# Bundled first load, a later mean square and a last feed-forward product in two parts, in a conditioned transformer block

## The chip, the cores and the metric

The kernel runs on all 8 cores of one Trainium2 chip, in two dies of four. Each core computes 4 of the 32 batches and no core talks to another. The time is device microseconds of the slowest core. Each core has TensorE (PE, matmuls; PEld is its weight load), VectorE (DVE), ScalarE (ACT), GpSimd (POOL) and SyncE (SP, which here only issues DMAs). ACT can issue DMAs too.

## The reference, cut to what is computed

For each batch of 128 tokens with 128 features and 16 heads of 8: a self attention on conditioned inputs, a second attention to a side sequence, a gate, and a gated feed-forward, all in float32.

```
x = rmsnorm(tokens, attn_norm_w)
scale, shift = split(modulation @ film_w.T + film_b)
x = x * (1 + 0.1 * tanh(scale)) + shift
q, k, v = split(x @ qkv_w.T + qkv_b);  q, k = rope(q), rope(k)
tokens = tokens + masked_attn(q, k, v, valid) @ out_w.T + out_b
query, src = rmsnorm(tokens, sq_norm_w), rmsnorm(seq_tokens, s_norm_w)
cq, ck, cv = query @ wq.T + bq, src @ wk.T + bk, src @ wv.T + bv
update = (masked_attn(cq, ck, cv, svalid) @ mha_out_w.T + mha_out_b) * valid_rows
tokens = tokens + sigmoid([tokens, update] @ gate_w.T + gate_b) * update
g, val = split(rmsnorm(tokens, ffn_norm_w) @ gu_w.T + gu_b)
out = tokens + (silu(g) * val) @ down_w.T + down_b
```

## The kernel before

Features lie on the 128 partitions and tokens run along the row, except where a softmax or a norm needs tokens on the partitions. Every engine has its own program, written out by hand in `build`; semaphores order them, and nothing is reordered by a planner. PSUM has eight banks: `ps_a` and `ps_b` (two each) for attention scores, `ps_o` for the weighted values, `ps_g` (G0, G1, G2) for everything else. `take` gives a product the less recently used of G0 and G1 unless a bank is named, and waits until its last readers are done with it; `taken` waits for all (or the first few) readers of a product.

**Start (lines 513 to 531 on SP, 660 on ACT).** SP issues `x_in` (two of the four batches, 128 KB), the FiLM weights (part of `we`, 128 KB) and `eye` (a unit matrix, 64 KB). It waits for `x_in`, then issues the q/k weights (256 KB) and the rotation tables `turns` (128 KB); it waits for the FiLM weights, then issues the other half of `x_in`, the value weights and, after another wait, the rest. ACT issues `col` (28 columns of biases, norm weights, the condition and 0/1 picks, 14 KB) and then the mask: one row of 512 bytes for each core, read for each of the 128 partitions.

**From the first loads to the first scores.** ACT squares `x_in` row by row (line 664) and takes the mean (741); GpSimd copies `pick` out of `col` (617), then takes the root (545); VectorE scales (`x_n`, 935). TensorE runs 8 warm-up matmuls whose result nobody reads (232), the FiLM product (240), transposes `x_n` with `eye` (247), runs 3 more warm-ups, then `rotated(0)` and `rotated(1)`: the q and k projections of batches 0 and 1, four 128x128 products each (256; each float32 product stands as two rows in the trace), and 2 more warm-ups. ACT writes `xm`, the conditioned input (671). VectorE rotates (848), ACT and VectorE spread q over heads (`by_head`, 685 and 857). Burst 0 follows.

**Bursts.** `burst(k)` is a stretch of TensorE work for one half of an attention of one batch: score products whose row maxima VectorE reduces (301, 319, 862), and the scores again, transposed and with the maxima subtracted (311, 325), which ACT exponentiates (`probs`, 697). Both go in four head steps h = 0 to 3. Odd bursts 5, 7, 9 and 11 carry a passenger: after h = 1, `mean_square` (370) takes the mean of `sq2`, the squares that ACT has made of the batch's new tokens (712); ACT (708) and GpSimd (541) make a root of it, `turn_root` (376) spreads it, and `norm2` feeds the query product of the second attention (267, key `cq`).

**End.** For each batch `hidden_units` makes `g` and `val` in one bank each (395, 399), ACT takes a tanh of `g` (732), VectorE `hidden_1` (911) and `hidden_2` (917), each over 512 columns; `down` (413) multiplies the four 128-column blocks of `hid` and sums them in PSUM; `keep_result` (922) adds the residual and SP stores it. Batch 3 is the last, and behind its `hidden_2` nothing else is left to do.

## Time and profile before

| | us |
|---|---|
| median of 2 runs | 88.16 (87.98 to 88.34) |
| the profiled execution | 88.23 |
| its span, slowest core (core 1) | 86.5 |
| spans of the 8 cores | 85.3 to 86.5 |
| busy: PE, PEld, DVE, ACT, POOL | 77.3, 59.7, 52.5, 45.3, 28.7 |

The span runs from the first to the last instruction of a core. Busy times are sums over the span; what a part of the span is worth is read from the waits in that part.

### The profile page before, as it was taken

Reading aid. Unit: us, or ns where it says so; the run is one execution under the profiler, and the core shown is the slowest. Engines: PE = TensorE matmul, PEld = TensorE weight load, DVE = VectorE, ACT = ScalarE, POOL = GpSimd, SP = SyncE. Lnnn points to the kernel's source line nnn. Section 1 sums busy time; section 2 is a strip of 40 time slices with the busy share of each in tenths; the row PEclk is TensorE's granted clock in tenths of the full one; section 3 lists DMA queues with packets and bytes.
Section 4 is the critical chain, followed back from the end, with each engine's and each line's share of the span. In section 5 each row is a group of like instructions: output and inputs, shape, how many; then the busy total and the mean of one; then the engine's idle time right before and its main releaser. Section 6 shows DMA issues by size and latency. Waiting matters only on the chain.

```text
span 86.5 us, 2711 instructions; the slowest of 8 cores (85.3 to 86.5 us)
## 1 busy us (share of the span) xinstructions
PE 77.3 (89%) x1111; PEld 59.7 (69%) x1111; DVE 52.5 (61%) x132; ACT 45.3 (52%) x116; POOL 28.7 (33%) x63
## 2 busy tenths in 40 slices
PE   3936999799989999999999999798899999999970
PEld 1305696588958658868667567666786779889950
DVE  4514259899567477577777666677711677648340
ACT  2701818657798873772572572873728835521200
POOL 7840042756900225524524624604201300340000
DMA  0428299810000000000000000000000000100111
GB/s 9 117 26 265 55 284 136 327 78 8 4 8 0 4 8 0 0 8 0 0 0 8 0 4 8 0 0 8 0 0 0 8 0 0 30 0 8 30 30 30
DMA packets 2484, 3.24 MB, mean 37 GB/s; under 512 B 412, under 2 KB 1820, under 8 KB 2472
## 3 DMA queue, kind: packets, MB, share of 16 engines
q1 hardware_dynamic: 2184, 2.99, 12.1%
q10 hardware_dynamic: 288, 0.08, 0.9%
q8 instruction: 9, 0.15, 0.7%
q14 instruction: 3, 0.02, 0.1%
HBM read 2.80 MB, written 0.26 MB: 35 GB/s over the span
## 4 chain that ended last, share of the span: by engine, by line
PE 68%; ACT 12%; DMA 7%; issue 5%; DVE 4%; SPq 1%; DVEq 0%
PE ps_a L319 10%; ACT probs L697 8%; DMA eye<-tables 7%; PE ps_o L349 7%; PE ps_g L256 6%; PE ps_b L325 5%; PE ps_g L399 4%; PE ps_g L319 4%; PE ps_g L267 4%; PE ps_a L301 3%; PE ps_g L413 3%; PE ps_b L399 2%; PE ps_g L262 2%; PE ps_b L232 2%; PE ps_b L311 2%
## 5 line engine op out<-in xcount | busy, mean ns | idle before, releaser
L697 ACT ACTIVATE probs<-ps_b 128x512 f32<-128x512 f32 x30 | 16.7, 596 | 12.2 <-PE ps_b L325 12.2
L325 PE MATMUL ps_b<-by_head,keys 32*128 32x128 f32 x240 | 17.7, 274 | 0.0
L862 DVE TENSOR_REDUCE top<-ps_a 128x4 f32<-128x512 f32 x21 | 13.9, 684 | 5.8 <-PE ps_a L319 3.2
L319 PE MATMUL ps_a<-keys,by_head 32*128 32x128 f32 x168 | 17.0, 275 | 0.0
L325 PEld LDWEIGHTS ps_b<-by_head,keys 32*128 32x128 f32 x240 | 16.2, 186 | 0.0
L319 PEld LDWEIGHTS ps_a<-keys,by_head 32*128 32x128 f32 x168 | 15.7, 186 | 0.2
L349 PE MATMUL ps_o<-probs,v_pad 128*32 128x128 f32 x256 | 10.3, 279 | 0.7 <-ACT probs L697 0.2
L541 POOL TENSOR_TENSOR rt<-ms,minus_half 128x1 f32<-128x1 f32 x8 | 4.4, 552 | 18.4 <-ACT ms L708 18.4
L319 PE MATMUL ps_g<-keys,by_head 32*128 32x128 f32 x72 | 10.1, 274 | 0.0
L319 PEld LDWEIGHTS ps_g<-keys,by_head 32*128 32x128 f32 x72 | 9.3, 186 | 0.1
L349 PEld LDWEIGHTS ps_o<-probs,v_pad 128*32 128x32 f32 x256 | 6.0, 109 | 2.9 <-ACT probs L697 1.8
L591 POOL TENSOR_TENSOR by_head<-cross_q,col 128x512 f32<-128x512 f32 x4 | 4.5, 1128 | 10.0 <-ACT cross_q L690 10.0
L862 DVE TENSOR_REDUCE top<-ps_g 128x4 f32<-128x512 f32 x9 | 6.2, 686 | 2.4 <-PE ps_a L319 2.4
L311 PE MATMUL ps_b<-top_t,ones_mask 32*128 32x512 bf16 x30 | 7.2, 385 | 0.4
L232 PE MATMUL ps_b<-warm 128*128 128x512 bf16 x13 | 5.8, 606 | 1.3 <-POOL warm L609 1.3
L256 PE MATMUL ps_g<-xm,we 128*128 128x128 f32 x32 | 5.9, 353 | 0.6 <-ACT xm L671 0.6
L256 PEld LDWEIGHTS ps_g<-xm,we 128*128 128x128 f32 x32 | 5.6, 261 | 1.3 <-issue 1.2
L870 DVE STREAM_TRANSPOSE turned<-ps_o 128x256 f32<-128x256 f32 x8 | 3.6, 450 | 4.4 <-PE ps_o L349 4.4
L301 PE MATMUL ps_a<-ones_mask,pick 32*128 32x512 bf16 x21 | 6.1, 383 | 0.1
L703 ACT ACTIVATE top_t<-ps_g 128x512 bf16<-128x512 bf16 x8 | 4.8, 603 | 1.1 <-PE ps_g L334 1.1
L605 POOL CAST top_part<-top 128x16 bf16<-128x16 f32 x8 | 2.0, 253 | 9.1 <-DVE top L862 8.7
L545 POOL TENSOR_TENSOR rt<-ms,minus_half 128x2 f32<-128x2 f32 (+1 forms) x3 | 2.4, 813 | 6.8 <-ACT ms L741 6.0
(174 smaller groups left out, 162.0 us busy)
## 6 DMA issues: line engine op xcount, KB each, us to landing
wl<-w_late SPq DMA_DIRECT2D x1, 960.0 KB, 6.9
x_in<-x_tok SPq DMA_DIRECT2D x2, 128.0 KB, 3.0
we<-w_early SPq DMA_DIRECT2D x1, 256.0 KB, 5.4
s_in<-side_tok SPq DMA_DIRECT2D x1, 256.0 KB, 3.2
wm<-w_mid SPq DMA_DIRECT2D x1, 256.0 KB, 3.9
x_t<-x_feat SPq DMA_DIRECT2D x1, 256.0 KB, 4.1
out<-result SPq DMA_DIRECT2D x4, 64.0 KB, 1.6
we<-w_early SPq DMA_DIRECT2D x1, 128.0 KB, 5.1
```

The source lines that it names most:

```text
L232: pe.matmul(ps_b[k % 2][:, :], warm[:, 0:128], warm[:, :], start=True, stop=True)
L256: mm = pe.matmul(to[:, of(i)], we[:, w, :], xm[:, of(b)], start=True, stop=True)
L301: pe.matmul(bank_of_a(n, j)[:, :].rearrange("q (h k) -> q h k", h=HT), pick[rows, :], ones_mask[rows, of(b)].unsqueeze(1).to_broadcast([QU ...
L311: pe.matmul(bank_of_b(n, j)[:, :], ones_mask[rows, of(b)], top_t[rows, n % 2, :], start=True, stop=False)
L319: mm = pe.matmul(bank_of_a(n, j)[:, of(h)], by_head[ph][rows, b, h, :], keys[ph][rows, of(b)], start=False, stop=h == HT - 1)
L325: mm = pe.matmul(bank_of_b(n, j)[:, of(h)], keys[ph][rows, of(b)], by_head[ph][rows, b, h, :], start=False, stop=h == HT - 1)
L349: mm = pe.matmul(ps_o[32 * c:32 * c + 32, u * 256:(u + 1) * 256].rearrange("p (b r q) -> p r b q", r=2, q=32)[:, r], v_pad[ph][:, b, at:at ...
L399: mm = pe.matmul(to[:, of(j)], wl[:, at + j, :], norm3[:, of(b)], start=False, stop=j == CH - 1)
L591: pool.tensor_tensor(by_head[CROSS][:, b, :, :], cross_q[:, of(b)].unsqueeze(1).to_broadcast([D, HT, S]), col[:, C_HEAD:C_HEAD + HT].unsqu ...
L697: act.activation(probs[:, n % 2, j * HT * S:(j + 1) * HT * S], bank_of_b(n, j)[:, :], ACT.Exp, scale=SCALE).then_inc(exp_done, 1)
L703: act.activation(top_t[:, n % 2, :], src[:, :].bitcast(BF16)[:, 0:HT * S], ACT.Copy).then_inc(taken_sem(("top", n)), 1)
L862: dve.tensor_reduce(top[:, n, HT * j:HT * (j + 1)], bank_of_a(n, j)[:, :].rearrange("p (h k) -> p h k", h=HT), AX.X, ALU.max, negate=True) ...
```

## The change

Four things change.

- The FiLM weights, `eye` and `col` become one tensor `first` (412 columns of float32, 206 KB), packed on the host and loaded by one DMA on SP behind `x_in`. All that read `col` or `eye` now waits for `first`. ACT issues only the mask. The warm-ups become 6, then 1 between the FiLM product and the transpose, 2 ahead of `rotated(0)`, 3 behind `rotated(1)`. GpSimd adds batch 0's rotated key ahead of the root for the second half of `x`.
- `mean_square` moves from head step 2 to head step 3 of its burst.
- The query product of the second attention goes into the bank that held the root, so the later products of G0 and G1 swap places.
- For batch 3, `hidden_2` is two instructions of 256 columns, and `down` waits for the first before its first block and for the second before its third.

```diff
--- before.py
+++ after.py
@@ -43,7 +43,8 @@
-W_FILM, W_Q, W_QS, W_K, W_KS, W_V, N_EARLY = 0, 2, 3, 4, 5, 6, 7
+W_Q, W_QS, W_K, W_KS, W_V, N_EARLY = 0, 1, 2, 3, 4, 5
+F_FILM, F_EYE, F_COL = 0, 2 * D, 3 * D
...
-WARM_0, WARM_1, WARM_2 = 8, 3, 2
-I_EYE, I_COS, I_SIN = 0, 1, 2
+N_FIRST = F_COL + N_C
+WARM_0, WARM_1, WARM_2, WARM_3 = 6, 1, 2, 3
...
-        eye = sb("eye", [128, 128])
+        first = sb("first", [D, N_FIRST])
+        film_w, eye, col = first[:, F_FILM:F_EYE], first[:, F_EYE:F_COL], first[:, F_COL:]
         turns = sb("turns", [D, 2, S])
-        col = sb("col", [D, N_C])
...
+        def parts_of(b):
+
+            return [slice(0, CH * S)] if b < NB - 1 else [slice(i * CH * S // 2, (i + 1) * CH * S // 2) for i in range(2)]
...
@@ film() @@
-                pe.wait_ge(wf_s, 16)
-                pe.wait_ge(col_s, 16)
+                pe.wait_ge(first_s, 16)
...
-                    mm = pe.matmul(to[:, n * NB:(n + 1) * NB], we[:, W_FILM + n, :], col[:, C_COND:C_COND + NB],
+                    mm = pe.matmul(to[:, n * NB:(n + 1) * NB], film_w[:, of(n)], col[:, C_COND:C_COND + NB],
...
@@ burst() @@
-                    if h == 2 and squares_of is not None:
+                    if h == HT - 1 and squares_of is not None:
...
@@ hidden_units(), down() @@
+                readers *= 2 if b == NB - 1 and half == 1 else 1
...
-                taken(pe, ("val", b))
+                taken(pe, ("val", b), 1)
                 for j in range(CH):
+                    if b == NB - 1 and j == CH // 2:
+                        taken(pe, ("val", b))
...
@@ start of TensorE's program @@
             warm_up(WARM_0)
             film()
-            pe.wait_ge(eye_s, 16)
+            warm_up(WARM_1)
             pe.wait_ge(x_normed, 1)
             turn(("xm", 0), x_n, 0, PB, PB)
-            warm_up(WARM_1)
+            warm_up(WARM_2)
             rotated(0, G2)
             rotated(1, G0)
-            warm_up(WARM_2)
+            warm_up(WARM_3)
...
-                        dense(("cq", n), wm[:, W_CQ, :], norm2[:, of(n)])
+                        dense(("cq", n), wm[:, W_CQ, :], norm2[:, of(n)], 1, held_at[("r2", n)][0])
...
@@ sync @@
             sp.dma_start(x_in[:, 0:PB, :], x_tok[:, 0:PB, :]).then_inc(x_in_s[0], 16)
-            sp.dma_start(we[:, W_FILM:W_Q, :], w_early[:, W_FILM:W_Q, :]).then_inc(wf_s, 16)
-            sp.dma_start(eye[:, :], tables[:, I_EYE, :]).then_inc(eye_s, 16)
+            sp.dma_start(first[:, :], firsts).then_inc(first_s, 16)
             sp.wait_ge(x_in_s[0], 16)
             sp.dma_start(we[:, W_Q:W_V, :], w_early[:, W_Q:W_V, :]).then_inc(we_s, 16)
-            sp.dma_start(turns[:, :, :], tables[:, I_COS:I_SIN + 1, :]).then_inc(turns_s, 16)
-            sp.wait_ge(wf_s, 16)
+            sp.dma_start(turns[:, :, :], tables).then_inc(turns_s, 16)
+            sp.wait_ge(first_s, 16)
             sp.dma_start(x_in[:, PB:, :], x_tok[:, PB:, :]).then_inc(x_in_s[1], 16)
...
@@ gpsimd @@
-            pool.wait_ge(col_s, 16)
+            pool.wait_ge(first_s, 16)
             pool.tensor_copy(pick[:, :], col[:, C_PICK:C_PICK + 1].to_broadcast([128, 128])).then_inc(pick_set, 1)
...
             pool.wait_ge(pads_set, 5)
+            add_turned(0, (1,))
             pool.wait_ge(mean_set[0], PAIRS)
             root(0, slice(PB, NB))
             pool.wait_ge(root_set[0], PAIRS)
-            add_turned(0, (1,))
             add_turned(1)
...
@@ scalar @@
-            act.dma_start(col[:, :], cols).then_inc(col_s, 16)
-            act.dma_start(mask_u8[:, :], mask.to_broadcast([128, T])).then_inc(mask_s, 16)
...
+            act.dma_start(mask_u8[:, :], mask.to_broadcast([128, T])).then_inc(mask_s, 16)
             act.wait_ge(x_in_s[0], 16)
...
@@ hidden_2() on VectorE @@
-                dve.tensor_tensor(hid[:, b, :], src[:, :], hid[:, b, :], ALU.mult).then_inc(taken_sem(("val", b)), 1)
+                for part in parts_of(b):
+                    dve.tensor_tensor(hid[:, b, part], src[:, part], hid[:, b, part], ALU.mult
+                                      ).then_inc(taken_sem(("val", b)), 1)
...
@@ kernel(), on the host @@
-            "cols": np.ascontiguousarray(np.concatenate(
-                [np.stack(columns, axis=1), given["cond_1024"][own].T, picks.astype(np.float32),
+            "firsts": np.ascontiguousarray(np.concatenate(
+                [*(w.T for w in film_w), np.eye(D, dtype=np.float32), np.stack(columns, axis=1), given["cond_1024"][own].T, picks.astype(np.float32),
                  np.stack([qkv_b[2][kept], in_b[2][kept]], axis=1)], axis=1)),
```

How TensorE's program starts, before the change (`warm` is the warm-up tile, `xm` the conditioned input, `eye` the unit matrix):

```order
L232 MATMUL ps_b<-warm 128x512 x8
L240 MATMUL ps_g<-col,we 128x4 x2
L247 MATMUL ps_g<-eye,x_n 128x128 x2
L232 MATMUL ps_b<-warm 128x512 x3
L256 MATMUL ps_g<-xm,we 128x128 x8
L232 MATMUL ps_b<-warm 128x512 x2
L301 MATMUL ps_a<-ones_mask,pick 128x512 x2
```

And of the changed kernel, the same place:

```order
L237 MATMUL ps_b<-warm 128x512 x6
L244 MATMUL ps_g<-first 128x4 x2
L237 MATMUL ps_b<-warm 128x512
L251 MATMUL ps_g<-first,x_n 128x128 x2
L237 MATMUL ps_b<-warm 128x512 x2
L260 MATMUL ps_g<-xm,we 128x128 x8
L237 MATMUL ps_b<-warm 128x512 x3
L305 MATMUL ps_a<-ones_mask,pick 128x512 x2
```

The FiLM product and the transpose now read the same tensor, one warm-up stands between them, two instead of three between the transpose and the projections, and three instead of two ahead of burst 0.

GpSimd's program at its start, before, with the semaphores that each instruction waits for (`rt` is a root, `ms` a mean):

```order
L615 MEMSET v_pad 128x1664
L617 CAST pick<-col 128x128 [waits cols_loaded]
L545 ISA
L545 TENSOR_TENSOR rt<-ms,minus_half 128x2 [waits mean0_set,consts_set]
...
L545 TENSOR_TENSOR rt<-ms,minus_half 128x2 [waits mean0_set,pads_set]
L579 TENSOR_TENSOR keys<-keys,sined_k 128x128 [waits bank2_emptied,root0_set]
```

And of the changed kernel:

```order
L621 MEMSET v_pad 128x1664
L623 CAST pick<-first 128x128 [waits first_loaded]
L551 ISA
L551 TENSOR_TENSOR rt<-ms,minus_half 128x2 [waits mean0_set,consts_set]
...
L585 TENSOR_TENSOR keys<-keys,sined_k 128x128 [waits bank2_emptied,pads_set]
L551 TENSOR_TENSOR rt<-ms,minus_half 128x2 [waits mean0_set]
```

The copy of `pick` stands where it stood, ahead of the first root, and waits for another load; the second root and the key sum have changed places.

TensorE's burst 5, before (`sq` are the squares; each pair of rows L319 and L325 is one head step):

```order
L311 MATMUL ps_b<-top_t,ones_mask 128x512 x2
L319 MATMUL ps_a<-keys,by_head 128x128 x2
L325 MATMUL ps_b<-by_head,keys 128x128 x2
L319 MATMUL ps_a<-keys,by_head 128x128 x2
L325 MATMUL ps_b<-by_head,keys 128x128 x2
L370 MATMUL ps_g<-mean_col,sq 128x1
L319 MATMUL ps_a<-keys,by_head 128x128 x2
L325 MATMUL ps_b<-by_head,keys 128x128 x2
L319 MATMUL ps_a<-keys,by_head 128x128 x2
L325 MATMUL ps_b<-by_head,keys 128x128 x2
```

And of the changed kernel:

```order
L315 MATMUL ps_b<-top_t,ones_mask 128x512 x2
L323 MATMUL ps_a<-keys,by_head 128x128 x2
L329 MATMUL ps_b<-by_head,keys 128x128 x2
L323 MATMUL ps_a<-keys,by_head 128x128 x2
L329 MATMUL ps_b<-by_head,keys 128x128 x2
L323 MATMUL ps_a<-keys,by_head 128x128 x2
L329 MATMUL ps_b<-by_head,keys 128x128 x2
L374 MATMUL ps_g<-mean_col,sq 128x1
L323 MATMUL ps_a<-keys,by_head 128x128 x2
L329 MATMUL ps_b<-by_head,keys 128x128 x2
```

The mean square has moved behind the third of the four head steps.

## Rows read from the trace of the kernel before

**Rows 1.** The page's first line, of the slowest core.

```profile
span 86.5 us, 2711 instructions; the slowest of 8 cores (85.3 to 86.5 us)
```

**Rows 2.** Chain of work that ended last, core 1: start us, us, what.

```profile
0.74 0.38 SPq L514
1.18 0.42 SPq L515
1.65 6.45 DMA eye<-tables
8.14 0.69 PE ps_g L247 x2
8.83 1.28 PE ps_b L232 x3
10.11 3.41 PE ps_g L256 x16
13.53 0.56 PE ps_b L232 x2
```

**Rows 3.** Timeline of core 5: start us, us, engine, line, operation, idle before.

```profile
7.14 0.69 PE L247 MATMUL ps_g<-eye,x_n 128*128 128x128 f32 x2 [0.93 <-DMA eye<-tables]
...
13.01 0.39 PE L301 MATMUL ps_a<-ones_mask,pick 32*128 32x512 bf16 x2 [1.04 <-ACT by_head L685]
```

**Rows 4.** Timeline of core 1, its first 15 us.

```profile
1.17 0.45 ACTq L661 DMA_DIRECT2D mask_u<-mask  x1
...
3.33 0.33 SPq L518 DMA_DIRECT2D we<-w_early  x1
...
3.79 0.29 POOL L617 CAST pick<-col 128x128 bf16<-128x128 f32 x1
...
4.58 0.72 POOL L545 TENSOR_TENSOR rt<-ms,minus_half 128x2 f32<-128x2 f32 x1 [0.50 <-ACT ms L741]
...
5.33 0.43 DVE L935 TENSOR_TENSOR x_n<-x_in,rt 128x256 f32<-128x256 f32 x1 [1.83 <-POOL rt L545]
...
6.32 1.01 PE L240 MATMUL ps_g<-col,we 128*128 128x4 f32 x4 [1.41 <-DMA we<-w_early]
...
14.19 0.39 PE L301 MATMUL ps_a<-ones_mask,pick 32*128 32x512 bf16 x2
```

**Rows 5.** DMA issues, core 1: queue, count, size, median us from issue to landing.

```profile
we<-w_early SPq DMA_DIRECT2D x1, 256.0 KB, 5.4
...
mask_u<-mask ACTq DMA_DIRECT2D x1, 64.0 KB, 6.3
eye<-tables SPq DMA_DIRECT2D x1, 64.0 KB, 6.5
```

**Rows 6.** Stretches of core 1: busy by engine, then PEclk, DMA share, GB/s.

```profile
2.00:3.00 1.00, 1.00 (x4) 0.31 (x3) 0.89 (x2) 0.94 (x1) 0.94 (x4) 1.00 0.72 202
3.00:6.50 3.50, 2.09 (x6) 0.64 (x5) 0.92 (x2) 1.00 (x5) 2.15 (x7) 1.00 0.27 36
6.50:9.00 2.50, 1.68 (x7) 1.32 (x8) 1.20 (x5) 0.31 (x2) 0.00 (x0) 1.00 0.83 252
```

**Rows 7.** Timeline of core 1 around the mean square of burst 7.

```profile
35.74 0.31 ACT L712 ACTIVATE sq<-t 128x128 f32<-128x128 f32 x1 [0.41 <-DVE t L887]
...
35.97 0.27 PE L325 MATMUL ps_b<-by_head,keys 32*128 32x128 f32 x2
...
36.17 0.38 PE L370 MATMUL ps_g<-mean_col,sq 128*128 128x1 f32 x2
...
36.93 0.56 POOL L541 TENSOR_TENSOR rt<-ms,minus_half 128x1 f32<-128x1 f32 x1 [0.81 <-ACT ms L708]
...
38.05 0.32 PE L376 MATMUL ps_g<-eye,rt 128*128 128x128 f32 x1
```

**Rows 8.** Chain of work that ended last, core 1, its end.

```profile
82.18 0.70 DVE hid L917
...
83.02 1.14 PE ps_g L413 x8
```

More of the change, by code:

```diff
@@ L65, in wait, with build @@
         eng.wait_ge(sem, value)
-def build(nc, x_tok, x_feat, side_tok, mask, tables, cols, w_early, w_mid, w_late, gu_rows, out):
+def build(nc, x_tok, x_feat, side_tok, mask, tables, firsts, w_early, w_mid, w_late, gu_rows, out):
     with ExitStack() as ctx:
@@ L134, in build @@
         x_in_s = [sem(f"x{p}_loaded") for p in range(PAIRS)]
-        s_in_s, x_t_s, mask_s, eye_s, turns_s, col_s, wf_s, we_s, wv_s, wm_s, wl_s, gu_s = (sem(n) for n in (
-            "side_loaded", "x_feat_loaded", "mask_loaded", "eye_loaded", "turns_loaded", "cols_loaded", "film_loaded",
+        s_in_s, x_t_s, mask_s, first_s, turns_s, we_s, wv_s, wm_s, wl_s, gu_s = (sem(n) for n in (
+            "side_loaded", "x_feat_loaded", "mask_loaded", "first_loaded", "turns_loaded",
             "early_loaded", "values_loaded", "mid_loaded", "late_loaded", "gu_rows_loaded"))
@@ L942, in _ @@
             dve.wait_ge(film_set, 1)
-            dve.wait_ge(col_s, 16)
+            dve.wait_ge(first_s, 16)
             dve.tensor_scalar(film_mul[:, :], film_th[:, :], col[:, C_ANW:C_ANW + 1], None, ALU.mult
@@ L1030, in position_tables @@
     return np.ascontiguousarray(np.stack(
-        [np.eye(128, dtype=np.float32), np.tile(cos_rows, (H, 1)), np.tile(sin_rows, (H, 1))], axis=1),
+        [np.tile(cos_rows, (H, 1)), np.tile(sin_rows, (H, 1))], axis=1),
         np.float32)
@@ L1057 @@
         "tables": position_tables(),
-        "w_early": turned(*film_w, qkv_w[0], qkv_w[0][swapped], qkv_w[1], qkv_w[1][swapped], qkv_w[2]),
+        "w_early": turned(qkv_w[0], qkv_w[0][swapped], qkv_w[1], qkv_w[1][swapped], qkv_w[2]),
         "w_mid": turned(given["out_w"][:, kept], *in_w),
@@ L1088 @@
                            kind="ExternalInput").ap()
-            for name in ("x_tok", "x_feat", "side_tok", "mask", "tables", "cols", "w_early", "w_mid", "w_late",
+            for name in ("x_tok", "x_feat", "side_tok", "mask", "tables", "firsts", "w_early", "w_mid", "w_late",
                          "gu_rows")]
```

## The prediction

> **What bounds the kernel now.** The profiled execution took 88.23 us, of which the slowest core's span is 86.5 [rows 1]; 1.73 us lie outside the span. The median of the two timed runs is 88.16, so the sum below, made against 88.23, also stands for the median.
>
> I read first the chain of work that ended last, in order of time [rows 2]. It starts on SP: two loads are issued, then `eye` is issued at 1.65 and lands 6.45 later, at 8.10. Only then can TensorE transpose the first half of `x` (0.69), run three warm-up matmuls (1.28, 0.43 each), and project batches 0 and 1 (16 rows in 3.41, 0.213 each, so 1.70 for batch 0's eight). Batch 0's rotation and heads follow, and burst 0 starts at 14.19 [rows 4]: 14.19 - 10.11 - 1.70 = 2.38 after batch 0's projection.
>
> Then I compared cores. Core 5 is one of the two shortest, at the page's lower end [rows 1]: there `eye` arrives at 7.14 and burst 0 starts at 13.01 [rows 3], so 72.29 of its 85.3 us lie behind that point. On core 1 it is 86.5 - 14.19 = 72.31. From burst 0 on all cores take the same time; what differs is when the first loads land. **Whatever moves burst 0 on the slowest core moves the result one for one.**
>
> Third, why `eye` is so late. `x_in` (128 KB, issued at 0.74) has landed by 3.33, when SP, which waits for it, issues the q/k weights [rows 2, 4]. `eye`, 64 KB, takes 6.5, and the mask, 64 KB, takes 6.3 [rows 5]. The stretches tell when [rows 6]: 202 GB/s in 2 to 3 us, 36 GB/s in 3 to 6.5, with the DMA engines 27% busy, then 252 GB/s. The slow stretch ends shortly before the mask lands (1.17 + 6.3 = 7.5). The mask is the only load there whose 128 destination rows all read one source row. I take the mask for what holds up its neighbours; nothing in these rows proves it.
>
> **The change, part by part.**
>
> *Loads.* `cols` leaves the ACT queue, so the mask is issued at 0.74 instead of 1.17, at the same moment as `x_in`. The film weights, `eye` and `cols` become one load, `first`, of 412 columns (128 x 1,648 B = 206 KB), issued where the film load is now, at 1.18 [rows 2]. Call its landing F. What waits for F now:
> - TensorE's film product, and behind it (in order) the transpose;
> - GpSimd's `pick` copy. Before, it waited for `cols` alone and ran at 3.79; the root for the first half of `x` is queued behind it, at 4.58 [rows 4]. In the new order `pick` still stands ahead of that root, so the root can't start before F + 0.3.
>
> The new chain from F: `pick` 0.29, root 0.72, `x_n` 0.43 [rows 4], and about 0.13 for four handovers, makes F + 1.57 before the transpose may start. TensorE's own work ahead of it is shorter: film product 1.01 [rows 4] plus one warm-up 0.43 = F + 1.44. Then transpose 0.69, two warm-ups 0.85, batch 0's projection 1.70, and 2.38 to burst 0: **burst 0 at F + 7.19**. The first half of `xm` runs on ACT beside the two warm-ups; the chain now passes through three of them and not through `xm` [rows 2], so it doesn't bind. The break-even on core 1 is F = 14.19 - 7.19 = 7.00: `first` has to land 1.1 us before `eye` does now. Fewer warm-ups ahead (6 for 8) cost nothing directly, as they end before F either way.
>
> This is at the lower of TensorE's two levels, 1.2 GHz (0.213 us a row), which core 1 shows through the whole projection although the granted clock reads 1.00 [rows 2, 6]. Behind it the two warm-ups take 0.56, 0.28 each: the clock has risen. They end at 14.09, 0.10 before burst 0, so they bind about as much as the heads do. A third costs between 0 (if the clock rises earlier, the heads bind) and 0.43 (at the low level); I take **+0.1**.
>
> Bounds of F. From below: like `x_in`, 2.6 us after its issue, plus the 78 KB more at 202 GB/s (0.4) [rows 6]: 1.18 + 3.0 = 4.2. From above: where `eye` lands now, 8.10, as `first` is the load behind `x_in`'s 128 KB as `eye` is behind film's, plus 142 KB more at 252 GB/s (0.56): 8.7. I take 7.4, nearest to the mask's row: issued 0.43 earlier it lands at about 7.0, and `eye` landed 0.6 behind it; I take 0.4, since there are fewer pieces ahead of it. Burst 0 then starts at 14.6: **+0.4**.
>
> `x_in` now shares its engines with the mask from the start. If it lands like the 128 KB film load, which had the mask beside it and took 5.1 (6.32 - 1.18, [rows 2, 4]), it lands at 5.9 instead of 3.33; `x_n` needs 5.76 - 3.33 = 2.43 from there, so 8.3 against F + 1.5 = 8.9: hidden behind `first`. Here a rule speaks against the change. The Trainium skill, "DMA: Bandwidth & Descriptors", section "Issuing engines are not separate DMA queues", says that loads issued from ACT and SP run on the same 16 engines and interleave. By that rule moving the mask to the head of ACT's queue doesn't take it out of `x_in`'s way but puts it there; a reader who thinks of separate queues would book the mask's 0.43 as a gain.
>
> The q/k weights are issued when `x_in` has landed; they take 5.4 now from 3.33, through the slow stretch [rows 4, 5]. Issued at 5.9 and taking `x_in`'s 2.6 plus 128 KB more at 252 GB/s (0.5) [rows 6], they land near 9.0, before the projection at F + 3.1.
>
> *GpSimd's order.* Batch 0's key sum moves ahead of the second root. The second root was done early and its consumer comes after batch 0's heads: 0.
>
> *Late mean square.* In four bursts TensorE takes the mean of squares after the third head step instead of the second. Now it starts 0.12 after ACT's square ends (36.05 to 36.17), while the row before it started at 35.97 and rows follow each other by 0.11 [rows 7]: it waits 0.09. One step later (two rows, 0.22) nothing is waited for. The four bursts read alike: 4 x 0.10 = **-0.4**, on the chain, since ACT's exponentials wait for the burst's end. From below 0, from above 0.5. The mean comes out 0.1 later; its root ends at 37.49 and is used at 38.05 [rows 7], so 0.5 covers it.
>
> *Query product in the root's bank.* The bank is empty when it is taken: it was waited for anyway. 0.
>
> *Last batch in two parts.* Now the product takes 0.70, 0.14 pass, and eight rows take 1.14 [rows 8]. A half is 128 x 256; the nearest row, `x_n` of that size, takes 0.43 [rows 4]. TensorE starts after 0.43 + 0.14, and by the time its first four rows end (0.57 later) the second half is there (0.86 + 0.14 = 1.00 < 1.14). End after 0.57 + 1.14 = 1.71 against 1.98: **-0.27**; if the second wait breaks the pipeline once more by 0.14, -0.13.
>
> Sum: 88.23 + 0.4 + 0.1 - 0.4 - 0.27 = 88.06, so **88.1**.
>
> **The rivals.**
> - *The slow stretch shrinks (86.9).* If the mask slows the others only while its first packets run, starting it earlier empties the engines earlier, and `first`, one piece in place of three, lands at 6.2: burst 0 at 13.4, -0.8. For it: the stretch has a clear end [rows 6]. Against: it moves by 0.43 at most. 88.23 - 0.8 + 0.1 - 0.67 = 86.86.
> - *The bundle lands as `x_in` does, at 4.2 (86.3).* Then `x_n` (5.76) and film are ready early, and the q/k weights are late next: 3.33 + 5.4 = 8.73 instead of 10.11 for the projection, -1.4, so 88.23 - 1.4 + 0.1 - 0.67 = 86.26. Against: 36 GB/s up to 6.5. The Trainium skill, "DMA: Bandwidth & Descriptors", section "Rules for kernel authors", favours this: many small transfers are to be coalesced into one. Its fit for one transfer (2.0 us plus bytes over 436 GB/s, for GpSimd-issued ones) would give 2.5 us, an estimate from that page, and F = 3.7; `eye`'s 6.5 for 64 KB disagrees.
> - *`x_in` is starved (89.1, slower than before).* If the mask's packets go in turn with `x_in`'s to the end, `x_in` lands with the mask near 7.0 and `first` behind it at 8.4: burst 0 at 15.6, +1.4, 88.23 + 1.4 + 0.1 - 0.67 = 89.06. For it: the film load's 5.1 beside the mask. It decides from F = 7.6, where the front's loss eats the other gains (7.00 + 0.67 - 0.1).
> - *The later parts do nothing (88.7).* If the waits only move elsewhere, 88.23 + 0.5.
>
> **How the numbers follow.** Forecast (F between 6.8 and 7.9; 87.4 to 88.6) 0.50; stretch shrinks 0.20; `x_in` starved 0.17; bundle early 0.08; no later gain 0.05. The range 86.6 to 89.2 leaves out the early bundle and the far end of the starved case, under 0.2. About 2% (1.76 us) is what a measurement can tell from no change. Faster than that (under 86.4) needs the early bundle and a piece of the first rival: 0.08; slower (over 89.9) would need F above 9.2, beyond the upper bound: 0.04; within, 0.88.
>
> **What would show it.** ACT's first square well after 3.33 and the stretch of some 40 GB/s from about 2 us on; `pick` at F, the first root right behind it, `x_n` 1.5 after F, burst 0 at F + 7.2. In the four bursts L374 starts 0.11 behind the row before it. At the end two halves of about 0.43, and the last product starting 0.27 earlier. The prediction is wrong if `x_in` still lands by 3.5, or if F is under 6.8 or over 7.9 on the slowest core.

## The result and the profile after

The changed kernel takes 88.65 us (median) against 88.25 for the kernel before on the same chip: 1.0049 times its time, 95% interval 1.0032 to 1.0065. That is within 2%, as forecast, but it is 0.4 us slower where 0.1 us faster was forecast. Some executions of these kernels ran at a lower granted clock and took longer, among them eight of the twelve with the mask later (89.4 to 93.7 us) and the profiled one with two products apart (there only cores at a clock of 0.98 or more are read); every ratio leaves them out. The profiled execution took 88.52 us against 88.23, with this first line of the page, which answers to [rows 1]:

```profile
span 86.7 us, 2706 instructions; the slowest of 8 cores (85.4 to 86.7 us)
```

**The front.** Timeline of core 3, the slowest: the moment `x_in` and `first` are seen to have landed, where [rows 4] had 3.33 and 6.32.

```profile
5.78 0.31 ACT L668 ACTIVATE junk<-x_in 128x128 bf16<-128x128 f32 x1 [3.32 <-DMA x_in<-x_tok]
...
7.37 1.02 PE L244 MATMUL ps_g<-first 128*128 128x4 f32 x4 [3.31 <-DMA first<-firsts]
```

`x_in` comes 2.45 later than before and `first` at F = 7.37. The chain of work that ended last goes on from there (start us, us, what); it answers to [rows 2].

```profile
7.38 0.13 POOL pick L623
...
7.72 0.73 POOL rt L551
8.47 0.44 DVE x_n L942
8.95 0.69 PE ps_g L251 x2
9.64 0.85 PE ps_b L237 x2
10.49 1.93 PE ps_g L260 x8
...
13.93 0.70 ACT by_head L689 x2
...
14.77 0.39 PE ps_a L305 x2
```

`pick`, root and `x_n` now stand one behind the other after F; the transpose starts at F + 1.58. Burst 0 starts at 14.77, 0.58 later than on the slowest core before.

The projection's eight rows of batch 0 take 1.93 on this chain, where they were booked at 1.70. The timeline of the same core shows what the chain leaves out:

```profile
9.76 0.81 ACT L675 ACTIVATE xm<-ps_g,film 128x128 f32<-128x128 f32 x2 [1.06 <-PE ps_g L251]
...
10.33 3.46 PEld L260 LDWEIGHTS ps_g<-xm,we 128*128 128x128 f32 x16 [0.75 <-DMA we<-w_early]
10.36 3.62 PE L260 MATMUL ps_g<-xm,we 128*128 128x128 f32 x16
```

The first of the two `xm` instructions takes 0.46 and ends at 10.22; only then are the first weights loaded (10.33). The q/k weights, which the row names, had landed at 9.66 (5.77 + 3.89). So TensorE starts the projection 0.07 later than its warm-ups' pace would let it (the second one started at 9.86 and a warm-up takes 0.43), and the first row is followed by the second after 0.34 in place of 0.21. Before, the first weights were loaded 0.38 ahead of their row, which took 0.21. On all eight cores of the changed kernel the first row takes 0.34 or 0.35. With the 0.07 that is 0.20 of the 0.23 that came on top: `xm` binds.

The loads (queue, count, size, us from issue to landing), beside [rows 5]:

```profile
we<-w_early SPq DMA_DIRECT2D x1, 256.0 KB, 3.9
first<-firsts SPq DMA_DIRECT2D x1, 206.0 KB, 6.2
mask_u<-mask ACTq DMA_DIRECT2D x1, 64.0 KB, 6.0
```

And the stretches of core 3, with the columns of [rows 6] (the last two are the DMA engines' busy share and GB/s):

```profile
2.00:3.00 1.00, 1.00 (x4) 0.30 (x3) 0.89 (x2) 0.46 (x1) 0.94 (x4) 1.00 0.65 69
...
5.00:6.00 1.00, 0.00 (x0) 0.00 (x0) 0.00 (x0) 0.22 (x2) 0.00 (x0) 1.00 0.22 33
6.00:7.00 1.00, 0.00 (x0) 0.00 (x0) 0.00 (x0) 0.77 (x5) 0.00 (x0) 1.00 0.74 213
```

Before, the stretch from 2 to 3 us ran at 202 GB/s, and only then came the slow stretch. Now it is slow from the start: the mask begins at the same moment as `x_in`, and both crawl.

**Behind burst 0.** From burst 0 to the end of the span it is 86.7 - 14.77 = 71.93 on core 3, against 72.31 on core 1 before; over all cores the figures are 71.91 to 72.03 and 72.17 to 72.31, on average 0.29 less. The end of the timeline shows where (start us, us, engine, line, operation); it answers to [rows 8].

```profile
82.74 0.76 DVE L923 TENSOR_TENSOR hid<-ps_a,hid 128x256 f32<-128x256 f32 x2
...
83.31 1.13 PE L420 MATMUL ps_g<-hid,wl 128*128 128x128 f32 x8
```

From the product's start to the end of the last eight rows it is 82.74 to 84.44, 1.70 for 1.98 before. That is the whole gain behind burst 0, so the late mean square gave nothing. Burst 7, beside [rows 7] (PEld rows are weight loads):

```profile
36.32 0.31 ACT L716 ACTIVATE sq<-t 128x128 f32<-128x128 f32 x1 [0.41 <-DVE t L892]
...
36.66 0.19 PEld L329 LDWEIGHTS ps_b<-by_head,keys 32*128 32x128 f32 x2
...
36.77 0.27 PE L329 MATMUL ps_b<-by_head,keys 32*128 32x128 f32 x2
36.97 0.30 PEld L374 LDWEIGHTS ps_g<-mean_col,sq 128*128 128x128 f32 x2
36.98 0.38 PE L374 MATMUL ps_g<-mean_col,sq 128*128 128x1 f32 x2
...
37.29 0.37 PE L323 MATMUL ps_a<-keys,by_head 32*128 32x128 f32 x1
```

ACT's square ends at 36.63, 0.35 ahead of the mean square, so nothing is waited for now. Yet the gap to the score row ahead of it is 0.21 (36.77 to 36.98), as large as the 0.20 of before (35.97 to 36.17). It is 0.20 in each of the four bursts on each of the eight cores of either kernel, whether the squares have been ready for 0.09 to 0.12, as before, or for 0.31 to 0.35, as now.

### The profile page after: what moved, and what is told of

Read it like the earlier page. It is cut to its first block, busy times and chain, and to the rows that moved or that the text cites. A ratio compares the mean times of both kernels' runs of the same rounds, so it can differ in the third digit from the quotient of the medians.

```text
span 86.7 us, 2706 instructions; the slowest of 8 cores (85.4 to 86.7 us)
## 1 busy us (share of the span) xinstructions
PE 76.6 (88%) x1110; PEld 59.2 (68%) x1110; DVE 52.6 (61%) x133; ACT 45.4 (52%) x116; POOL 28.9 (33%) x63
## 4 chain that ended last, share of the span: by engine, by line
PE 67%; ACT 12%; issue 10%; POOL 5%; DVE 4%; POOLq 0%
PE ps_a L323 10%; ACT probs L701 8%; PE ps_o L353 6%; PE ps_b L329 5%; PE ps_g L260 5%; PE ps_g L404 4%; PE ps_g L323 4%; PE ps_g L271 4%; PE ps_a L305 3%; PE ps_g L420 3%; PE ps_b L404 2%; PE ps_g L266 2%; PE ps_a L404 2%; PE ps_b L315 2%; PE ps_g L251 2%
## 5 line engine op out<-in xcount | busy, mean ns | idle before, releaser
L597 POOL TENSOR_TENSOR by_head<-cross_q,first 128x512 f32<-128x512 f32 x4 | 4.5, 1126 | 9.2 <-ACT cross_q L694 9.2
L237 PE MATMUL ps_b<-warm 128*128 128x512 bf16 x12 | 5.2, 564 | 1.3 <-POOL warm L615 1.3
L404 PEld LDWEIGHTS ps_g<-norm,wl 128*128 128x128 f32 x32 | 4.2, 192 | 0.1
```

The source lines that it names most:

```text
L237: pe.matmul(ps_b[k % 2][:, :], warm[:, 0:128], warm[:, :], start=True, stop=True)
L404: mm = pe.matmul(to[:, of(j)], wl[:, at + j, :], norm3[:, of(b)], start=False, stop=j == CH - 1)
L597: pool.tensor_tensor(by_head[CROSS][:, b, :, :], cross_q[:, of(b)].unsqueeze(1).to_broadcast([D, HT, S]), col[:, C_HEAD:C_HEAD + HT].unsqu ...
```

## The experiments: the loads

Two theories for the lost 0.4. One: the mask, whose 128 rows are all read from one row of 512 bytes, holds up whatever is loaded beside it, and the change put it beside `x_in`. The other: the bundle itself, one load of 206 KB in place of three small ones.

**The load part alone.** The kernel after with the other three edits undone; what is left of the change is the bundle, the mask's place, the warm-ups and GpSimd's order.

```diff
-                    if h == HT - 1 and squares_of is not None:
+                    if h == 2 and squares_of is not None:
...
-                        dense(("cq", n), wm[:, W_CQ, :], norm2[:, of(n)], 1, held_at[("r2", n)][0])
+                        dense(("cq", n), wm[:, W_CQ, :], norm2[:, of(n)])
...  (and hidden_2 of batch 3 in one part again)
```

> The load part alone (one bundled load, mask at the head of ACT's queue, warm-ups, order of GpSimd), with the mean square, the query product's bank and the last product as before. My theory: the whole loss is here, because the mask now runs beside x_in and because pick, and behind it the first root, wait for the bundle. The changed kernel gained 0.27 at its end and nothing in the bursts, so this one should be 0.3 slower than the changed kernel, 88.9 against 88.25 before, a ratio of 1.007 to 1.009. Rival: the loss comes from the moved mean square or the swapped banks, and this one is at 88.2 to 88.4.

Measured: 88.65 us, ratio 1.0064 [1.0031, 1.0097]. The loss lies in this part: +0.56 by this ratio, a little under what was expected. Burst 0 starts at 14.54 on its slowest core, whose granted clock was 0.50 from 9 to 12 us, and at 14.49 on the next slowest, at full granted clock, against 14.19 in [rows 4].

**The mask ahead of `col`.** The kernel before, its three loads apart, with the mask issued first on ACT and `col` behind it.

```diff
-            act.dma_start(col[:, :], cols).then_inc(col_s, 16)
             act.dma_start(mask_u8[:, :], mask.to_broadcast([128, T])).then_inc(mask_s, 16)
+            act.dma_start(col[:, :], cols).then_inc(col_s, 16)
```

> The kernel before with one change: ACT issues the mask ahead of cols, so it starts at 0.74 beside x_in, as in the kernel after; the three loads stay apart. It separates the two parts of the load change. If the mask's earlier start is what delays the first loads, x_in lands at 5 to 6 here too (3.0 to 3.3 before), cols becomes late as well, and burst 0 lies at or behind that of before: ratio 1.00 to 1.02. If bundling three loads into one is what costs, x_in may be late but eye lands about 0.4 earlier (the mask is done earlier): ratio 0.995 to 1.00.

Measured: 88.89 us, ratio 1.0071 [1.0045, 1.0097]. Timeline of its slowest core, core 1:

```profile
0.73 0.41 ACTq L660 DMA_DIRECT2D mask_u<-mask  x1
...
5.64 0.31 ACT L664 ACTIVATE junk<-x_in 128x128 bf16<-128x128 f32 x1 [2.71 <-DMA x_in<-x_tok]
...
7.00 0.29 POOL L617 CAST pick<-col 128x128 bf16<-128x128 f32 x1 [3.15 <-DMA col<-cols]
...
7.08 0.99 PE L240 MATMUL ps_g<-col,we 128*128 128x4 f32 x4 [2.17 <-DMA col<-cols]
...
14.67 0.39 PE L301 MATMUL ps_a<-ones_mask,pick 32*128 32x512 bf16 x2
```

`x_in` lands at 5.64 in place of 3.33, `col` (14 KB) at 7.0 in place of 3.8, and burst 0 starts at 14.67. Swapping these two lines alone costs as much as the whole load change, so no bundle is needed for the loss. The swap moves two loads: the mask starts 0.44 earlier and `col` 0.43 later, behind it. `x_in`, issued at the same moment as before, shows what the mask's earlier start does. Burst 0 waits for `col`: `pick` starts when it lands, root and `x_n` follow, and the transpose starts 1.57 behind the film product, as in the kernel after. How much of the loss the late `x_in` would make by itself, this run does not tell.

**The mask as 128 rows in memory.** The host writes the row 128 times, and the load reads 128 different rows of the same size. It was done to the kernel after and to the kernel before.

```diff
-            act.dma_start(mask_u8[:, :], mask.to_broadcast([128, T])).then_inc(mask_s, 16)
+            act.dma_start(mask_u8[:, :], mask).then_inc(mask_s, 16)
...
-            "mask": np.ascontiguousarray(given["mask_BxS_bk0"][own].reshape(1, T)),
+            "mask": np.repeat(np.ascontiguousarray(given["mask_BxS_bk0"][own].reshape(1, T)), 128, axis=0),
```

> The changed kernel with the mask row repeated 128 times by the host in the mask's input, so that each partition reads a row of its own; same bytes, same queue, same moment. Theory: 128 reads of one 512-byte row are what holds up the engines between 2 and 6 us. Then x_in lands near 3.3 instead of 5.1 to 6.1, the bundle near 4.5 to 5.5, burst 0 on the slowest core starts near 12 instead of 14.77, and the time is 85.5 to 86.5. Rival (any 64 KB beside x_in does the same, since both queues share the engines): x_in still lands after 4.5 and the time stays within 0.4 of the changed kernel.

> The kernel before with the mask row repeated 128 times by the host, nothing else. Theory: eye lands near 4.5 to 5 instead of 8.10, the first half of x_n at 5.76 binds next, burst 0 near 11.9 instead of 14.19 and the time 85.7 to 86.3. Rival: eye is late because it is the third of small loads, each with its own fixed cost; then it stays near 7.5 to 8 and the time within 0.4 of 88.25.

Measured: 86.17 us, ratio 0.9763 [0.9726, 0.9800], on the kernel after; 86.16 us, 0.9778 [0.9745, 0.9811], on the kernel before. Loads and two stretches of the first (core 6):

```profile
first<-firsts SPq DMA_DIRECT2D x1, 206.0 KB, 3.9
mask_u<-mask ACTq DMA_DIRECT2D x1, 64.0 KB, 2.9
```

```profile
2.00:3.00 1.00, 1.00 (x4) 0.30 (x2) 0.89 (x2) 0.45 (x1) 0.94 (x4) 1.00 0.82 222
3.00:4.00 1.00, 1.00 (x3) 0.15 (x1) 0.50 (x1) 0.49 (x3) 0.85 (x1) 1.00 0.65 172
```

The mask's 64 KB, in 144 DMA packets as in the kernel after, take 2.9 instead of 6.0, `first` 3.9 instead of 6.2, and from 2 to 4 us the engines move 222 and 172 GB/s where they moved 69 and 58. The same bytes from different rows are worth 2.0 to 2.5 us in either kernel: that the reads of one row hold the others up is shown. The two kernels then take the same (86.17 and 86.16), though the first also has the 0.27 of the last product. With nothing in its way the front of the change so gains nothing that these two runs can show: by ratios and medians it is 0.1 to 0.3 behind, by burst 0 on the slowest cores 0.24 ahead (12.15 and 12.39), and either interval is about 0.3 wide to each side. In the kernel before, the q/k weights (3.23, 4.68 to land) become the last to arrive; in the kernel after, the film product and the root behind F.

**The mask later.** The kernel after, still with one row read 128 times, issued behind the mean of `x`'s first half.

```diff
-            act.dma_start(mask_u8[:, :], mask.to_broadcast([128, T])).then_inc(mask_s, 16)
...
             mean_of_x(0)
+            act.dma_start(mask_u8[:, :], mask.to_broadcast([128, T])).then_inc(mask_s, 16)
```

> The kernel after with one move: ACT issues the mask's load behind the mean of x's first half instead of at the head of its queue, with the same 128 reads of the one row. If those reads are what holds up the loads beside them, x_in lands at 3.2 to 3.5 and the bundle near 5, as in the run with the mask written out, and the slow stretch moves to about 4.7 to 9; the q/k weights then stand in it and become late: burst 0 between 12.2 and 13.6, time 86.2 to 87.7. If the slow start has another cause (the first loads of a program are slow whatever they are), x_in still lands at 5 to 6 and the time stays at 88.6.

Measured: ratio 0.9963 [0.9923, 1.0003], which is 87.8 us for 88.09, just above what was expected, with an interval that just holds no change. `x_in` lands at 2.9 to 3.2 and `first` at 3.85 to 5.2 over the cores, so the slow start was the mask's doing. What is late next stands on VectorE, on the slowest core:

```profile
9.81 0.69 DVE L956 TENSOR_REDUCE padded<-mask_u 128x4 f32<-128x512 uint8 x1 [3.72 <-DMA mask_u<-mask]
...
10.87 0.35 DVE L853 SCALAR_TENSOR_TENSOR keys<-ps_g,first,turns 128x128 f32<-128x128 f32 x1
```

The mask takes 5.8 from its issue at 4.01 and is there at 9.81. Batch 0's rotation is queued behind its reduction on VectorE, so burst 0 starts at 13.19 although the transpose ran at 5.67. Of burst 0's delay 1.6 is gone (14.77 before the move); the rest of the price of these reads is paid here.

**The root ahead of `pick`.** In the kernel after, GpSimd takes the first root before it copies `pick`, so that it doesn't stand behind F.

```diff
-            pool.wait_ge(first_s, 16)
-            pool.tensor_copy(pick[:, :], col[:, C_PICK:C_PICK + 1].to_broadcast([128, 128])).then_inc(pick_set, 1)
             pool.wait_ge(consts_set, 3)
             pool.wait_ge(mean_set[0], 1)
             root(0, slice(0, PB))
+            pool.wait_ge(first_s, 16)
+            pool.tensor_copy(pick[:, :], col[:, C_PICK:C_PICK + 1].to_broadcast([128, 128])).then_inc(pick_set, 1)
```

> The kernel after with one move: GpSimd takes the first root ahead of the pick copy, so it no longer stands behind the landing of the bundle (F). In the kernel after x_n comes at F + 1.1 and the transpose at F + 1.58, which is pick 0.29, root 0.72, x_n 0.42 and handovers. With the root first, the root runs when x_in has landed (5.8 + 1.1 = 6.9 on the slowest core), x_n is done by 8.1, and TensorE's own film product and one warm-up bind at F + 1.44. Expected: the transpose at F + 1.44, 0.14 earlier, ratio to before 1.002 to 1.004 instead of 1.005. Rival: the transpose is bound by x_in, not by F; then nothing changes (1.005).

Measured: ratio 1.0051 [1.0027, 1.0075]. The interval holds the expected 1.002 to 1.004 as well as the rival's 1.005; the traces tell the two apart. On the slowest core (4) the rival held. There `first` is there at 6.64, but the root comes later:

```profile
7.25 0.72 POOL L551 TENSOR_TENSOR rt<-ms,minus_half 128x2 f32<-128x2 f32 x1 [3.40 <-ACT ms L745]
```

There `x_in` landed at 6.0, and square, mean, root and `x_n` need 2.5 from it: the transpose starts at 8.55, F + 1.91. On the next slowest, core 7, `first` is there at 7.11, and the transpose starts at F + 1.42, as was expected. Both loads are late, and taking one of two late inputs off the chain leaves the other.

## The experiments: mean square and last product

Two theories for the mean square. Mine on record: it waits 0.09 for ACT's square, so one step later that is gone. The other, formed on the trace after: its gaps are the price of going from 32-row products, four of which stand side by side, to a 128-row one and back, and no place in the burst changes that.

**The late mean square alone, and the last product alone**, each in the kernel before.

```diff
-                    if h == 2 and squares_of is not None:
+                    if h == HT - 1 and squares_of is not None:
```

> The kernel before with the mean square moved to the last head step and nothing else. My prediction booked -0.4 us (ratio 0.9955). Theory now: the 0.2 us between the last 32-row score matmul and the 128-row mean square is there whether or not the squares are ready, so nothing was waited for: ratio 0.999 to 1.001. A third view, that it costs something because the mean comes 0.2 later: 1.002 or more.

Measured: 88.07 us, ratio 1.0002 [0.9977, 1.0027]. No effect, where 0.4 us would be 0.9955.

```diff
-                dve.tensor_tensor(hid[:, b, :], src[:, :], hid[:, b, :], ALU.mult).then_inc(taken_sem(("val", b)), 1)
+                for part in parts_of(b):
+                    dve.tensor_tensor(hid[:, b, part], src[:, part], hid[:, b, part], ALU.mult
+                                      ).then_inc(taken_sem(("val", b)), 1)
...
-                taken(pe, ("val", b))
+                taken(pe, ("val", b), 1)
                 for j in range(CH):
+                    if b == NB - 1 and j == CH // 2:
+                        taken(pe, ("val", b))
```

> The kernel before with the last batch's feed-forward product in two halves and nothing else. The two traces read -0.27 us there (1.98 to 1.71 from the product's start to the end of the last eight rows). If that is the whole effect: ratio 0.996 to 0.998 (0.27 / 88.2 = 0.3%). Rival: the late mean square and the tail each give a part that the other hides; then this run gives 0.999 or more.

Measured: 87.78 us, ratio 0.9959 [0.9929, 0.9988]: -0.36 with an interval that holds -0.27. From burst 0 to the end it is 71.95 to 72.03 on its cores, on average 0.27 less than before.

**One more 128-row product, beside the mean square or apart from it.** In the kernel before, a product of `eye` and the column of 1/D goes into the same bank and is overwritten by the mean square. First directly ahead of it, then one head step ahead of it.

```diff
                     if h == 2 and squares_of is not None:
                         pe.wait_ge(sq2_set, squares_of + 1)
-                        mean_square(("ss2", squares_of), sq2[:, of(squares_of)])
+                        to, done = take(("ss2", squares_of))
+                        pe.matmul(to[:, 0:1], eye[:, :], mean_col[:, :], start=True, stop=True)
+                        pe.matmul(to[:, 0:1], sq2[:, of(squares_of)], mean_col[:, :], start=True, stop=True
+                                  ).then_inc(done, 1)
...  (apart: take and the first of the two stand under "if h == 1")
```

> The kernel before with a second 128-row product of one column (identity by the column of 1/D, written to the same bank and then overwritten) directly ahead of each of the four means of squares, behind the second head step. If the 0.41 a burst is the price of changing between 32-row and 128-row products, a second 128-row product beside the first pays no change, only its own rows: 4 x 0.1 to 0.15 more, ratio 1.003 to 1.007 (0.4 to 0.6 us). If each mean square costs 0.41 by itself: 4 x 0.41 = 1.6 us, 1.018.

> As the run with two products together, but the extra one stands behind the first head step and the mean of squares behind the second, with two score rows (0.22) between. Now there are two changes there and back in each of the four bursts: 4 x 0.41 = 1.6 us more than before, ratio 1.015 to 1.02, by the theory that the change is what costs. If only the products themselves cost, the same as together, 1.003 to 1.007.

Measured: together 89.39 us, ratio 1.0126 [1.0092, 1.0160]; apart 91.02 us, ratio 1.0292 [1.0248, 1.0336]. Timeline of TensorE in burst 7, together (core 7):

```profile
36.57 0.27 PE L328 MATMUL ps_b<-by_head,keys 32*128 32x128 f32 x2
36.77 0.38 PE L317 MATMUL ps_g<-mean_col,eye 128*128 128x1 f32 x2
37.02 0.36 PE L318 MATMUL ps_g<-mean_col,sq 128*128 128x1 f32 x2
37.31 0.37 PE L322 MATMUL ps_a<-keys,by_head 32*128 32x128 f32 x1
```

and apart (core 2, at full granted clock):

```profile
35.45 0.27 PE L329 MATMUL ps_b<-by_head,keys 32*128 32x128 f32 x2
35.65 0.38 PE L316 MATMUL ps_g<-mean_col,eye 128*128 128x1 f32 x2
35.96 0.37 PE L323 MATMUL ps_a<-keys,by_head 32*128 32x128 f32 x1
...
36.17 0.27 PE L323 MATMUL ps_a<-keys,by_head 32*128 32x128 f32 x1
```

A product of `eye`, which reads no squares, has the same 0.20 ahead of it (35.45 to 35.65) and 0.31 behind it, and the first score row after it takes 0.21 instead of 0.11 to be followed by the next. From 35.45 to 36.17 it is 0.72 where two score rows would take 0.22: **one trip to a 128-row product and back costs 0.50**. A second 128-row product right behind the first costs 0.22 (37.31 - 36.57 = 0.74, where the kernel after has 37.29 - 36.77 = 0.52). From burst 0 to the end the runs take 0.86 more than before together (73.06 to 73.22 over the cores, middle 73.1) and 2.08 more apart (74.33 on core 2, 74.28 to 74.36 on the five cores read): 4 x 0.22 and 4 x 0.52. So the change of tile size is what costs. My figures for both runs were too low: for the one apart I had left out the slow first row on the way back, for the one together I had put the second product at 0.1 to 0.15. The ratios give 1.1 us (0.8 to 1.4) and 2.6 us (2.2 to 3.0); the part of the second beyond the 2.08 is not explained by these rows.

**The mean square behind the burst.** In the kernel before, it stands behind the last score row, where TensorE changes to 128-row transposes anyway.

```diff
-                burst(k, n if k % 2 and 0 <= n < NB else None)
+                burst(k)
+                if k % 2 and 0 <= n < NB:
+                    pe.wait_ge(sq2_set, n + 1)
+                    mean_square(("ss2", n), sq2[:, of(n)])
```

> The kernel before with the mean of squares taken out of the middle of its four bursts and put right behind the last score row, ahead of the 128-row transposes. In both kernels the mean square stands 0.20 behind the score row ahead of it and the next score row 0.32 behind the mean square, 0.52 for what would be 0.11 between two score rows: 0.41 a burst. Theory: this is the price of going from 32-row products to a 128-row one and back, wherever in the burst it stands; behind the burst there is only one such change anyway, so the burst is 0.4 shorter, and the root, which then starts about as late as now, makes its transpose wait up to 0.5: time 87.2 to 88.3. Rival: the mean square costs its 0.4 wherever it stands; then the score rows still end 0.4 earlier, but the transposes behind don't, and the late root adds up to 4 x 0.4: 88.6 to 90.

Measured: 87.80 us, ratio 0.9951 [0.9918, 0.9983], 0.43 us faster than before. Timeline of TensorE, burst 7 (core 3):

```profile
36.04 0.27 PE L322 MATMUL ps_b<-by_head,keys 32*128 32x128 f32 x2
36.25 0.38 PE L367 MATMUL ps_g<-mean_col,sq 128*128 128x1 f32 x2
36.49 0.38 PE L331 MATMUL ps_g<-eye_b,top_part 128*128 128x128 bf16 x4
...
37.71 0.29 PE L373 MATMUL ps_g<-eye,rt 128*128 128x128 f32 x1 [0.26 <-POOL rt L541]
```

The score rows follow each other without a break, and the mean square costs its own 0.24. Part of the gain goes back: the root is late and `turn_root` waits 0.26 for it. From burst 7 to burst 8 it is 3.92 against 4.05 before, and four of these 0.13 are the 0.5 by which the part behind burst 0 is shorter (71.76 on core 3).

**What pointed to something, together.** The kernel after with the mask as 128 rows, the root ahead of `pick`, no warm-up between film product and transpose, and the mean square behind the burst.

```diff
-WARM_0, WARM_1, WARM_2, WARM_3 = 6, 1, 2, 3
+WARM_0, WARM_1, WARM_2, WARM_3 = 6, 0, 2, 3
...  (and the three edits shown above)
```

> What the runs have pointed to, in one kernel: after, with the mask written out as 128 rows by the host, the first root ahead of the pick copy, no warm-up between the film product and the transpose, and the mean of squares behind the burst. After with the mask written out took 86.17; there the transpose started at F + 1.58 though x_in had landed 1.5 ahead of F, so with the root first and one warm-up less it can start at F + 1.03: up to -0.5, if the q/k weights have landed by then; the mean of squares behind the burst -0.43 as measured. Expected 85.2 to 85.9, ratio 0.967 to 0.974. If the clock rises later without the warm-up, the projection's rows give part of it back: 85.7 to 86.2.

Measured: 85.77 us, ratio 0.9723 [0.9689, 0.9757]: 2.4 us faster than before and the fastest of these kernels. Against the run with the mask as rows the 0.4 comes from behind burst 0 (71.5 against 71.9). The front gave nothing, as the chain of core 3 shows:

```profile
5.70 1.03 PE ps_g L244 x4
...
7.71 0.47 ACT xm L675
...
8.32 3.75 PE ps_g L260 x16
```

The projection starts at F + 2.62, 0.50 nearer to F than in the run with the mask as rows (8.20 for F = 5.08). But there 16 rows took 2.61, since TensorE reached its higher level (2.4 GHz) on the way, after it had worked since the film product with no pause over 0.12. Here it stopped 0.22 ahead of the projection for `xm`, and the 16 rows took 3.75, at the pace of the lower level (1.2 GHz) throughout; the granted clock reads 1.00 in both. Burst 0 came at F + 7.08 and F + 7.07. That the pause, or the warm-up taken out, is why the level stayed low is not shown: on core 3 of the kernel after, TensorE had no pause over 0.11 since the film product either, and its 16 rows took 3.62, at the lower pace as well.

## Why the prediction was right or wrong

**The step that failed is "Late mean square: -0.4".** It measured 0. The prediction read the 0.20 between the last score row and the mean square as 0.11 of row and 0.09 of wait for ACT's square. The mean square does start 0.12 after the square ends, but that is coincidence: the 0.20 is what a change to a 128-row product takes. The sign that the prediction named, L374 0.11 behind the row before it, came out as 0.21. This could have been seen in the trace of before: at the end of the same burst the transposes, of data that GpSimd had finished by 36.12, stand as far behind the last score row, while one score row stands 0.11 behind another (35.86 here, 35.97 in [rows 7]; timeline of core 1):

```profile
35.86 0.27 PE L325 MATMUL ps_b<-by_head,keys 32*128 32x128 f32 x2
...
36.94 0.28 PE L325 MATMUL ps_b<-by_head,keys 32*128 32x128 f32 x2
37.15 0.40 PE L334 MATMUL ps_g<-eye_b,top_part 128*128 128x128 bf16 x4
```

0.21 again. The Trainium skill, "TensorE: Matmul & The Clock Gate", section "The mechanism" (on packing small matmuls), says that a weight load runs beside matmuls that are under way only if it goes to another group of rows. A load of all 128 rows touches every group. At the change of tile size the rows after agree: a score row's weights are loaded at 36.66, 0.11 ahead of its matmul and while the one before runs, the mean square's at 36.97, together with its matmul. Among the 128-row products of the projection they do not: there the third row's weights are loaded at 10.71, while the two rows before it, on all 128 rows, are under way, and its matmul starts at 10.92 (timeline of core 3, after):

```profile
10.71 0.33 PEld L260 LDWEIGHTS ps_g<-xm,we 128*128 128x128 f32 x1
```

So that the change of tile size costs the 0.20 is shown, and why it does is not.

**The front, +0.5, measured +0.58.** F (7.4 for 7.37), `x_in` (5.9 for 5.78), the transpose (F + 1.57 for F + 1.58) and the start of the projection (F + 3.11 for F + 3.12) came as worked out. F is partly luck: the mask landed at 6.77 for 7.0, and `first` 0.56 behind it for 0.4. The projection's eight rows took 1.93 for 1.70. That is a second step that failed: the prediction let `xm` run beside the two warm-ups and not bind, and it binds, for 0.2. The third warm-up, booked at 0.1, cost nothing on this core: it ends at 14.63, when the heads end too. Burst 0 came at F + 7.40 for F + 7.29 with the warm-up.

**The mechanism of the front** was taken for likely and is now shown: the mask's single row holds up its neighbours, and starting it 0.44 earlier, beside `x_in`, delays that load by far more than that. The Trainium skill, "DMA: Bandwidth & Descriptors", section "Issuing engines are not separate DMA queues", was quoted against the change; the run with the mask ahead of `col` agrees with it, since a line moved on ACT's queue made a load on SP's 2.3 later. The rival built on coalescing (the bundle early, 86.3) gave nearly the right figure for a kernel without the single-row reads, 86.17, but not for its reason: three loads apart, and without the last product's 0.27, take 86.16.

**The rivals.** The one with the least chance (0.05), that the later parts do nothing, came nearest with its 88.7, and is half right: the mean square gave nothing, the last product its 0.27, and the front lost 0.08 more. `x_in` starved needed F at 7.6 or later; F was 7.37.

**The last product, -0.27**, measured -0.27 in both traces. **GpSimd's order and the root's bank, 0**: not tried by themselves; the last product accounts for all that changed behind burst 0, which leaves nothing for them.

With the measured terms the sum is 88.23 + 0.58 + 0 - 0.27 = 88.54, and the profiled execution took 88.52. That they agree to 0.02 is in part chance: the spans differ by 0.2, and the other 0.09 lie outside them. The forecast's -0.17 was a front's loss outweighed by two later gains, of which one did not exist.

## What to carry to other kernels

A gap between two instructions is a wait only if the same gap is absent where the same pair of shapes meets and nothing can be waited for: look for such a place before booking the gap as a gain. A 128-row product in the midst of 32-row ones cost about 0.5 us here, so it belongs where the tile size changes anyway. A small row read once for every partition belongs in memory once for every partition, or behind the loads that the first product waits for; bundling the others does not help against it.

## What the runs showed of the hardware

- On each of eight cores at once, 128 reads of one row of 512 bytes took 6.0 us and held the core's 16 DMA engines to 33 to 69 GB/s for some 4 us; 64 KB from 128 different rows took 2.9 us, beside others at 172 to 222 GB/s. Worth 2.0 to 2.5 us of 88.
- From a float32 32-row product to a 128-row one TensorE takes 0.20, in every burst and on every core looked at, and 0.31 more until the next 32-row one starts, whose successor comes 0.1 later than usual; a second 128-row product beside the first costs 0.22.
